# One-head attention layers written out, three turns in flight, and the output bias as a K=3 bfloat16 product

## The chip, the cores and the metric

The kernel runs on one core of one Trainium2 chip. The metric is the device time in microseconds (us) of one launch. The engines are called PE (matrix products and transposes), DVE (vector), ACT (scalar), POOL and SP (which only issues loads here).

## The reference, cut to what matters

Eight layers follow each other: four of attention against a context, four of feed-forward work, each added to the running x of 32 batches x 128 tokens x 128 features. Two of the attention layers have one head, and these are the ones that the change rewrites:

```python
# layer 0: q = layernorm(x), k = v = context (32, 120, 128)
kp = k @ Wk.T;  vp = v @ Wv.T + bv;  qp = q @ Wq.T + bq
probs = softmax(qp @ kp^T / sqrt(128));  x += (probs @ vp) @ Wo.T + bo
# layer 1: query = layernorm(x), key = value = context
k_proj = key @ W_k.T + b_k
scores = query @ k_proj^T + log(cell_mask) + log(seq_mask)
x += (softmax(scores) @ value) @ W_o.T + b_o
```

## The kernel before, in words

Everything is float32. `one_head` (line 285) is called twice: for layer 0 (`masked` False) and for layer 1 (`masked` True). A turn is four batches, 512 tokens, and there are eight turns. For one turn the work is, with the bank that PE writes:

- the tokens are normalised (DVE, L416), turned by four PE transposes (L521, bank 0) and copied by ACT (`xnT`, L390);
- PE multiplies the context by Wk (K, L525, bank 6); DVE copies it (`kT`, L435; with the bias in layer 1, L432);
- only in layer 0: V (L530, bank 7), copied with its bias by DVE (L438), and Q (L491, bank 1), copied with its bias by ACT (`qT`, L398); layer 1 loads the values instead;
- scores (L512, bank 2); in layer 1 DVE adds the logarithm of the mask (L448); DVE takes the maximum (L452) and changes its sign (L454); ACT does four exp with sums (L383); DVE takes the reciprocal (L424) and normalises (`Pn`, L426);
- PE turns the probabilities (L485, bank 4), ACT copies them (`PT`, L394), PE multiplies them by V (PV, L501, bank 5), ACT copies the result (`OT`, L402);
- the output in bank 3: first the bias, a product of a row of ones and the row `bo` (K=1, L545), then four products by Wo added to it (L550); DVE adds the bank to X (L458) and takes the statistics for the next layer (L463). In layer 0 DVE also makes a part of layer 1's mask in each turn (L565, L567).

Each engine runs a list of its own and waits on semaphores. `slots` (L340) writes a first slot, a hardware loop of three rounds of two slots, and two last slots. In slot s stand the first part of turn s (up to the scores) and the second part of turn s - 1 (from exp to the output), so two turns are in flight. The `Tally` class turns a turn number into a semaphore value; engines credit semaphores at the start. SP loads the context of a turn when K or V of two turns earlier has been computed, and in layer 0 one expert's weights behind it; in layer 1 the values, when PV of two turns earlier is done.

Of the kernel before, what the change touches and what calls it, by code (L numbers as in the profile page):

```python
# [284 lines left out]
def one_head(c, n, masked, scale):  # L285
# [8 lines left out]
    with ExitStack() as ctx:  # L294
# [5 lines left out]
        def sem(name):  # L300
            return take(f"{n}_{name}")

        xn, xnT = sb("xn", [S, QUAD, D]), sb("xnT", [D, TOK])
        ctxT = sb("ctxT", [D, 2, WK])
        qT = xnT if masked else sb("qT", [D, TOK])
        kT = sb("kT", [D, WK])
# [5 lines left out]
        sums, rcp = sb("sums", [S, QUAD]), sb("rcp", [S, QUAD])  # L312
        log_mask = c.wide[:, 0:B * KEYS]
        shifted, rooted = sem("shifted"), sem("rooted")

        ctx_in = [Tally(sem(f"ctx_in{k}"), 16) for k in range(2)]
        val_in = [Tally(sem(f"val_in{k}"), 16) for k in range(2)]
        normed = Tally(sem("normed"), QUAD)
        turned = Tally(sem("turned"), 1, 1)
        xnT_made = Tally(sem("xnT_made"), 1, 1)  # L320
        q_done, q_made = Tally(sem("q_done"), 1, 1), Tally(sem("q_made"), 1, 1)
        k_done, k_made = Tally(sem("k_done"), 1, 2), Tally(sem("k_made"), 1, 1)
        v_done, v_made = Tally(sem("v_done"), 1, 2), Tally(sem("v_made"), 1, 1)
        s_done = Tally(sem("s_done"), 1, 1)
        s_read = Tally(sem("s_read"), 1, 1)
        maxed = Tally(sem("maxed"), 1)
        exped = Tally(sem("exped"), 1, 1)
        scaled = Tally(sem("scaled"), 1, 1)
        p_turned = Tally(sem("p_turned"), 1, 1)
        pT_made = Tally(sem("pT_made"), 1, 1)  # L330
        pv_done = Tally(sem("pv_done"), 1, 2)
        oT_made = Tally(sem("oT_made"), 1, 1)
        o_done = Tally(sem("o_done"), 1, 1)
        added = Tally(sem("added"), 1, 1)
        summed = Tally(sem("summed"), 1)
        topped = Tally(sem("topped"), 1)
        block = ctx.enter_context(nc.Block())
        bank = c.bank

        def slots(eng, slot, first=None):  # L340

            if first:
                first(0)
            slot(0, 0, True, True, False)
            with eng.Fori(0, (TURNS - 2) // 2) as j:
                slot(j * 2 + 1, 1, True, True, True)
                slot(j * 2 + 2, 0, True, True, True)
            slot(TURNS - 1, 1, False, True, True)
            slot(TURNS, 0, False, False, True)

        @block.sync
        def _(sp):
            with sp.Fori(0, TURNS // 2) as j:
                for k in range(2):
                    turn = j * 2 + k
                    read = k_done if masked else v_done
                    sp.wait_ge(read.sem, read.at(turn, -2))
                    sp.dma_start(ctxT[:, k, :], c.ins["ctxT"][:, bass.ds(turn * WK, WK)]).then_inc(ctx_in[k].sem, 16)
                    if masked:
                        sp.wait_ge(pv_done.sem, pv_done.at(turn, -2))  # L360
                        sp.dma_start(V[:, k, :, :], c.ins["ctx"][:, bass.ds(turn * QUAD, QUAD), :]).then_inc(val_in[k].sem, 16)
                    else:
                        load_expert(c, sp, turn)
            if not masked:
                sp.wait_ge(c.rest_in, 16)

        @block.scalar
        def _(act):
            rstd_on_scalar(c, act, shifted, rooted)
            if not masked:  # L370
                act.wait_ge(ctx_in[0].sem, 16)
                mask_loads(c, act)
            for t in (xnT_made, exped, pT_made, oT_made) + (() if masked else (q_made,)):
                act.sem_inc(t.sem, t.credit)

            def slot(s, parity, norms, scores, output):
                last = s - 1
                if output:
                    act.wait_ge(maxed.sem, maxed.at(last, 0))
                    act.wait_ge(scaled.sem, scaled.at(last, -1))  # L380
                    for b in range(QUAD):
                        src = scored if masked else bank[2]
                        done = nc.scalar.activation(P[:, b, :], src[:, b * KEYS:(b + 1) * KEYS], ACT.Exp, scale=scale,  # L383
                                                    bias=neg_max[:, b:b + 1], accum_out=sums[:, b:b + 1])
                    done.then_inc(exped.sem, 1)
                if scores:
                    act.wait_ge(turned.sem, turned.at(s, 0))
                    read = s_done if masked else q_done
                    act.wait_ge(read.sem, read.at(s, -1))
                    nc.scalar.activation(xnT[:, :], bank[0][:, :], ACT.Copy).then_inc(xnT_made.sem, 1)  # L390
                if output:
                    act.wait_ge(p_turned.sem, p_turned.at(last, 0))
                    act.wait_ge(pv_done.sem, pv_done.at(last, -1))
                    nc.scalar.activation(PT[:, :], bank[4][0:KEYS, :], ACT.Copy).then_inc(pT_made.sem, 1)  # L394
                if scores and not masked:
                    act.wait_ge(q_done.sem, q_done.at(s, 0))
                    act.wait_ge(s_done.sem, s_done.at(s, -1))
                    nc.scalar.activation(qT[:, :], bank[1][:, :], ACT.Identity, bias=c.w("L0_bq")).then_inc(q_made.sem, 1)  # L398
                if output:
                    act.wait_ge(pv_done.sem, pv_done.at(last, 0))  # L400
                    act.wait_ge(o_done.sem, o_done.at(last, -1))
                    nc.scalar.activation(OT[:, :], bank[5][:, :], ACT.Copy).then_inc(oT_made.sem, 1)  # L402

            slots(act, slot)

        @block.vector
        def _(dve):
            rstd_on_vector(c, dve, shifted, rooted)
            for t in (scaled, added, k_made) + ((s_read,) if masked else (v_made,)):
                dve.sem_inc(t.sem, t.credit)  # L410

            def norm(turn):
                dve.wait_ge(turned.sem, turned.at(turn, -1))
                for b in range(QUAD):
                    at = turn * QUAD + b
                    nc.vector.tensor_scalar(xn[:, b, :], c.X[:, bass.ds(at, 1), :], c.stat[:, bass.ds(at, 1), 0],  # L416
                                            c.rstd[:, bass.ds(at, 1)], ALU.subtract, ALU.mult).then_inc(normed.sem, 1)

            def slot(s, parity, norms, scores, output):
                last = s - 1  # L420
                if output:
                    dve.wait_ge(exped.sem, exped.at(last, 0))
                    dve.wait_ge(p_turned.sem, p_turned.at(last, -1))
                    nc.vector.reciprocal(rcp[:, :], sums[:, :]).then_inc(summed.sem, 1)  # L424
                    dve.wait_ge(summed.sem, summed.at(last, 0))
                    nc.vector.tensor_tensor(Pn[:, :, :], P[:, :, :], rcp[:, :].unsqueeze(2).broadcast_to([S, QUAD, KEYS]),  # L426
                                            ALU.mult).then_inc(scaled.sem, 1)
                if scores:
                    dve.wait_ge(k_done.sem, k_done.at(s, 0))
                    dve.wait_ge(s_done.sem, s_done.at(s, -1))  # L430
                    if masked:
                        nc.vector.tensor_scalar(kT[:, :], bank[6][:, 0:WK], c.w("L1_bk"), None, ALU.add  # L432
                                                ).then_inc(k_made.sem, 1)
                    else:
                        nc.vector.tensor_copy(kT[:, :], bank[6][:, 0:WK]).then_inc(k_made.sem, 1)  # L435
                        dve.wait_ge(v_done.sem, v_done.at(s, 0))
                        dve.wait_ge(pv_done.sem, pv_done.at(s, -2))
                        nc.vector.tensor_tensor(V[:, parity, :, :], bank[7][0:KEYS, :].rearrange("k (b d) -> k b d", b=QUAD),  # L438
                                                c.w("L0_bv", KEYS).unsqueeze(1).broadcast_to([KEYS, QUAD, D]), ALU.add
                                                ).then_inc(v_made.sem, 1)  # L440
                if norms:
                    norm(s + 1)
# [2130 lines left out]
```

## Time and profile before

| | us |
|---|---|
| median of 3 runs (2041.92 to 2054.04) | 2046.86 |
| the profiled execution | 2045.05 |
| its span, first to last instruction | 2043.2 |

| stage (us from the span's start) | length | PE busy | DVE busy | ACT busy | clock |
|---|---|---|---|---|---|
| opening, 0 to 13.0 | 13.0 | 0.00 | 7.67 | 2.81 | - |
| one head, layer 0, 13.0 to 104.8 | 91.8 | 67.77 | 50.49 | 35.70 | 0.93 |
| experts, 104.8 to 664.2 | 559.4 | 530.07 | 442.56 | 316.32 | 0.96 |
| one head, layer 1, 664.2 to 779.8 | 115.6 | 89.39 | 46.57 | 31.95 | 0.53 |
| the rest, 779.8 to 2043.2 | 1263.4 | 933.20 | 937.86 | 803.27 | 0.85 |

The clock is the granted clock of PE as a share of 2.4 GHz; 0.50 is 1.2 GHz. PE's weight loads are counted apart (PEld) and overlap its products.

### The profile page before, as it was taken

What the parts mean: (1) busy time and instruction counts of PE and PEld (TensorE: products, weight loads), DVE (VectorE), ACT (ScalarE), POOL (GpSimd) and SP (SyncE); (2) the same over time, 40 slices, a digit from 0 to 9 for tenths busy, and PEclk for the clock granted to TensorE, in tenths of its full rate; (3) what the DMA queues carried; (4) which work ended last, traced back from release to release, by engine and by line L of the source; (5) the groups of instructions that cost most, each with busy time, mean ns of one, the idle gap of its engine ahead of it and who ended that gap; (6) DMA issues with size and microseconds to landing.
All of it is one profiled execution on the core that took longest, in us unless ns stands there. A gap on an engine that the chain in (4) does not pass through costs nothing. (4 is left out here: it accounts for less than half of the span.)

```text
span 2043.2 us, 48123 instructions
## 1 busy us (share of the span) xinstructions
PE 1620.4 (79%) x17107; PEld 1046.2 (51%) x17114; DVE 1485.1 (73%) x3617; ACT 1190.0 (58%) x2306; POOL 148.2 (7%) x164
## 2 busy tenths in 40 slices
PE   5759999999999786408999989995169849999555
PEld 4546666666665553104566546663158625665323
DVE  5577778787787436887777679985469776666678
ACT  3365555555555323874777667773168736666376
POOL 0000000000000000000000000003746600000000
PEclk9959999999999555759999989996579979999755
DMA  7119900000000100000003000000122230000000
GB/s 250 41 28 199 179 1 0 0 0 0 0 0 0 54 24 0 1 0 11 12 12 94 2 2 3 3 3 20 53 67 76 59 103 11 12 12 2 1 11 31
DMA packets 74968, 70.21 MB, mean 34 GB/s; under 512 B 8672, under 2 KB 65890, under 8 KB 74411
## 3 DMA queue, kind: packets, MB, share of 16 engines
q1 hardware_dynamic: 70063, 57.47, 11.9%
q0 software_dynamic: 4544, 8.47, 1.3%
q8 instruction: 110, 1.80, 0.4%
q10 hardware_dynamic: 192, 1.98, 0.3%
q14 instruction: 59, 0.48, 0.1%
HBM read 40.16 MB, written 28.66 MB: 34 GB/s over the span
## 5 line engine op out<-in xcount | busy, mean ns | idle before, releaser
L931 PE MATMUL banks<-E_XT,arena 128*128 (+1 forms) x1536 | 375.1, 381 | 7.8 <-ACTq L851 7.8
L861 ACT ACTIVATE E_H<-E_h 128x512 f16<-128x512 f32 x256 | 161.3, 630 | 225.2 <-DVE E_h L889 225.2
L889 DVE SCALAR_TENSOR_TENSOR E_h<-banks,E_act_out 128x512 f32<-128x512 f32 x256 | 176.1, 688 | 108.5 <-ACT E_act_out L870 101.6
L951 PEld LDWEIGHTS banks<-arena,E_H 128*128 128x128 f16 x3072 | 188.7, 98 | 73.6 <-DVE E_H L895 28.5
L951 PE MATMUL banks<-arena,E_H 128*128 128x128 f16 x3072 | 213.4, 219 | 7.7 <-DVE E_H L895 7.6
L931 PEld LDWEIGHTS banks<-E_XT,arena 128*128 128x128 f16 x1536 | 140.1, 98 | 130.9 <-ACTq L851 7.9
L1992 DVE TENSOR_REDUCE X_neg_max<-banks 128x8 f32<-128x960 f32 x128 | 148.0, 1156 | 46.3 <-PE banks L2173 45.9
L895 DVE SCALAR_TENSOR_TENSOR E_H<-E_h,E_H 128x512 f16<-128x512 f32 x256 | 174.3, 681 | 0.0
L870 ACT ACTIVATE E_act_out<-banks 128x512 f32<-128x512 f32 x256 | 148.3, 579 | 0.1
L1899 ACT ACTIVATE X_PT<-banks 120x1024 f32<-120x1024 f32 x64 | 65.5, 1024 | 56.2 <-PE banks L2192 56.2
L1645 PE MATMUL banks<-wide,G_WT_down 128*128 128x512 f32 x48 | 23.8, 638 | 80.2 <-DVE wide L1600 80.2
L2211 PE MATMUL banks<-X_PT,X_V 120*32 120x128 f32 x2048 | 82.9, 280 | 2.2 <-ACT X_negT L1888 1.3
L1085 POOL DMA_INDIRECT results<-wide,E_xt x78 | 79.8, 1023 | 63.4 <-ACT wide L1147 44.3
L1896 ACT ACTIVATE X_PT<-banks,X_shut_by_key 120x1024 f32<-120x1024 f32 x64 | 71.3, 1114 | 18.3 <-PE banks L2192 16.3
L1992 DVE TENSOR_REDUCE F_neg_max<-banks 128x8 f32<-128x1024 f32 x64 | 77.8, 1216 | 0.7 <-PE banks L2173 0.7
L2100 PE MATMUL banks<-X_halves,small 128*128 128x480 f16 (+1 forms) x256 | 71.8, 379 | 3.4 <-DVE X_halves L1955 3.2
L913 DVE SCALAR_TENSOR_TENSOR X<-banks,E_tmp,X 128x128 f32 (+1 forms) x256 | 71.7, 342 | 1.1 <-PE banks L951 1.1
L1899 ACT ACTIVATE F_PT<-banks 128x1024 f32<-128x1024 f32 x64 | 66.0, 1031 | 8.2 <-PE banks L2192 8.0
L2127 PE MATMUL banks<-small,X_OT 128*128 128x128 f32 x256 | 53.9, 292 | 17.5 <-ACT X_OT L1904 16.8
L2231 PE MATMUL banks<-ident 128*128 128x512 bf16 x108 | 34.3, 418 | 38.0 <-PEq L144 38.0
L1131 ACT ACTIVATE E_g<-banks,small 128x256 f32<-128x256 f32 x156 | 61.6, 498 | 0.1
L458 DVE TENSOR_TENSOR X<-X,banks 128x512 f32 (+1 forms) x16 | 11.0, 688 | 67.8 <-PE banks L550 67.8
(406 smaller groups left out, 3700.8 us busy)
## 6 DMA issues: line engine op xcount, KB each, us to landing
by_expert<-wide SPq DMA_DIRECT2D x1, 16770.0 KB, 97.5
E_xt<-by_expert SPq DMA_DIRECT2D x39, 130.0 KB, 2.2
wide<-results SPq DMA_DIRECT2D x8, 512.0 KB, 5.0
L_ctxT<-in_ctxT SPq DMA_DIRECT2D x16, 240.0 KB, 2.6
X_ctxT<-in_ctxT SPq DMA_DIRECT2D x16, 240.0 KB, 2.6
X<-in_x SPq DMA_DIRECT2D x4, 512.0 KB, 4.8
arena<-in_L_ffn_w_gate SPq DMA_DIRECT2D x8, 256.0 KB, 3.1
arena<-in_L_ffn_w_up SPq DMA_DIRECT2D x8, 256.0 KB, 3.8
```

Source lines behind the costliest of these rows:

```text
L861: nc.scalar.activation(H[:, u % 2, 0, :], h[:, u % 2, :], ACT.Copy, scale=H_UP).then_inc(h_high.sem, 1)
L870: nc.scalar.activation(act_out[:, t % 2, :], c.bank[t % 2][:, :], ACT.Silu, scale=1 / (X_UP * W_UP)).then_inc(acted.sem, 1)
L889: nc.vector.scalar_tensor_tensor(out=h[:, t % 2, :], in0=c.bank[2 + t % 2][:, :], scalar=1 / (X_UP * W_UP), in1=act_out[:, t % 2, :], op0= ...
L895: nc.vector.scalar_tensor_tensor(out=H[:, u % 2, 1, :], in0=h[:, u % 2, :], scalar=H_UP, in1=H[:, u % 2, 0, :], op0=ALU.mult, op1=ALU.subtract
L913: last = nc.vector.scalar_tensor_tensor(out=Xb, in0=c.bank[6 + e % 2][:, b * D:(b + 1) * D], scalar=factor[:, bass.ds(first + b, 1), e % E ...
L931: last = nc.tensor.matmul(bank[:, :], W[:, e, w_part, at:at + 128], XT[:, x_part, bass.ds(turn.i * TOK, TOK)], start=(k == 0), stop=(k == 2))
L951: last = nc.tensor.matmul(c.bank[6 + e % 2][:, b * D:(b + 1) * D], H[:, u % 2, h_part, b * S:(b + 1) * S], W[:, e % E, w_part, D_COLS + f ...
L1085: nc.gpsimd.indirect_dma_start(c.results, bass.IndirectOffsetOnAxis(xt[:, t % XBUF, k, D:D + 1].bitcast(I32), 0), y[:, t % 2, k, :], None, ...
L1899: nc.scalar.activation(PT[:, u % 2, :], ST_BANKS[0:NK, :], ACT.Exp).then_inc(exped.sem, 1)
L1992: nc.vector.tensor_reduce(neg_max[:, :], by_head.rearrange("q i (g k) -> q i g k", g=GROUPS), AX.X, ALU.max, negate=True).then_inc(maxed.s ...
L2100: last = nc.tensor.matmul(dst[:, 0:width], spread[:, 2 * k + half, g, :], halves[:, k, half, 0:width], start=(half == 0), stop=(half == 1))
L2211: last = nc.tensor.matmul(OT_BANK[32 * g:32 * g + 32, i * S:(i + 1) * S], V[:, slot.place(u), b, GROUPS * slot.rows(u, i)[0] + g, :], PT[: ...
```

## The change

Both layers are written out step by step, without a loop, and the semaphores count plain turn numbers. In step s three turns are in flight: the first part of turn s, the scores, maximum, exp and `Pn` of turn s - 1, and turned probabilities, PV and output of turn s - 2; DVE's addition to X is that of turn s - 3. `xnT` gets a second buffer. The copy of K moves from DVE to ACT. The bias is split at the start of the layer into three bfloat16 rows (`bo_parts`, made by seven linked DVE instructions on three partitions), and its product has K=3 in bfloat16. Loads are issued in the same order as before. `mask_for_layer1` and `load_expert` take plain slices. The code, cut to the order of a step:

In DVE's set-up, the rows of the bias:

```diff
+        bo_work, bo_rest, bo_parts = sb("bo_work", [3, 3, D], BF16), sb("bo_rest", [3, D]), sb("bo_parts", [3, D], BF16)
...
+                for k in (1, 2):
+                    setup.link(v.scalar_tensor_tensor(out=bo_parts[:, :], in0=parts[:, k, :], scalar=row[k],
+                                                      in1=bo_parts[:, :], op0=ALU.mult, op1=ALU.add))
...
+            norm(0)
+            output_bias()
+            for s in range(TURNS + 3):
```

ACT, one step:

```diff
+            for s in range(TURNS + 2):
+                t = s - 2
...
+                    nc.scalar.activation(PT[:, :], P_T[0:KEYS, :], ACT.Copy).then_inc(pT_made, 1)
+                t = s
...
+                    nc.scalar.activation(xnT[:, t % 2, :], X_T[:, :], ACT.Copy).then_inc(xnT_made, 1)
+                t = s - 1
...
+                        done = nc.scalar.activation(P[:, b, :], src[:, b * KEYS:(b + 1) * KEYS], ACT.Exp, scale=scale,
...
+                t = s - 2
...
+                    nc.scalar.activation(OT[:, :], PV[:, :], ACT.Copy).then_inc(oT_made, 1)
+                t = s
...
+                        nc.scalar.activation(kT[:, :], K_BANK[:, 0:WK], ACT.Copy).then_inc(kT_made, 1)
...
+                        nc.scalar.activation(qT[:, :], Q_BANK[:, :], ACT.Identity, bias=c.w("L0_bq")).then_inc(q_made, 1)
```

PE, one step:

```diff
+            for s in range(TURNS + 2):
+                t = s - 2
...
+                        done = nc.tensor.transpose(P_T[0:KEYS, b * S:(b + 1) * S], Pn[:, b, :], c.w("ident"))
...
+                t = s - 1
...
+                        done = nc.tensor.matmul(SCORES[:, b * KEYS:(b + 1) * KEYS], query, kT[:, b * KEYS:(b + 1) * KEYS],
...
+                t = s
...
+                        done = nc.tensor.transpose(X_T[:, b * S:(b + 1) * S], xn[:, b, :], c.w("ident"))
...
+                t = s - 2
...
+                        done = nc.tensor.matmul(PV[:, b * S:(b + 1) * S], V[:, t % 2, b, :], PT[:, b * S:(b + 1) * S],
...
+                t = s
...
+                    nc.tensor.matmul(K_BANK[:, 0:WK], c.w(n + "_wk"), ctxT[:, t % 2, :], start=True, stop=True).then_inc(k_done, 1)
...
+                t = s - 2
...
-                    nc.tensor.matmul(bank[3][:, :].rearrange("p (b d) -> p b d", b=QUAD), c.ones_row[:, :],
-                                     c.w(n + "_bo", 1).unsqueeze(1).broadcast_to([1, QUAD, D]), start=True, stop=False,
...
+                    nc.tensor.matmul(RESULT.rearrange("p (b d) -> p b d", b=QUAD), c.ones16[0:3, :],
+                                     bo_parts[:, :].unsqueeze(1).broadcast_to([3, QUAD, D]), start=True, stop=False,
...
+                        done = nc.tensor.matmul(RESULT[:, b * D:(b + 1) * D], OT[:, b * S:(b + 1) * S], c.w(n + "_wo"),
```

DVE's step is: addition to X of turn s - 3; masking, maximum and sign of turn s - 1; normalising of turn s + 1; statistics of turn s - 3; reciprocal and `Pn` of turn s - 1; in layer 0 the copy of V of turn s and the mask part of turn s - 3. V and Q of layer 0 stand between K and the bias on PE.

## Rows read from the trace of the kernel before

**Rows 1.** Windows, one turn of each layer: stretch, length, busy us by engine, PEclk.
```profile
46.23:55.62 9.39, 7.69 (x46) 5.54 (x46) 6.15 (x18) 3.96 (x12) 0.00 (x0) 1.00 0.34 101
703.91:717.16 13.25, 11.42 (x36) 7.84 (x37) 5.55 (x16) 3.29 (x11) 0.00 (x0) 0.50 0.12 37
```
**Rows 2.** Timeline, one turn of layer 0: start, length, engine, line, idle before.
```profile
46.23 0.65 PE L485 MATMUL banks<-small,L_Pn 128*120 128x128 f32 x4 [1.89 <-DVE L_Pn L426]
...
46.71 1.02 PE L491 MATMUL banks<-L_xnT,small 128*128 128x512 f32 x2
...
47.58 1.15 PE L501 MATMUL banks<-L_PT,L_V 120*128 120x128 f32 x8
...
48.56 1.11 PE L512 MATMUL banks<-L_kT,L_qT 128*128 128x120 f32 x8
48.76 0.60 ACT L402 ACTIVATE L_OT<-banks 128x512 f32<-128x512 f32 x1 [0.30 <-PE banks L501]
...
49.60 1.12 PE L545 MATMUL banks<-small,ones_row 1*128 1x512 f32 x2
49.70 0.66 DVE L452 TENSOR_REDUCE L_greatest<-banks 128x4 f32<-128x480 f32 x1 [1.35 <-PE banks L512]
...
50.60 0.36 ACT L383 ACTIVATE L_P<-banks,L_neg_max 128x120 f32<-128x120 f32 x1 [1.24 <-DVE L_neg_max L454]
...
50.65 1.16 PE L550 MATMUL banks<-small,L_OT 128*128 128x128 f32 x8
...
51.64 0.60 PE L521 MATMUL banks<-small,L_xn 128*128 128x128 f32 x4
51.87 0.22 ACT L383 ACTIVATION_READ_ACCUMULATOR L_P<-banks,L_neg_max 128x1 f32 x1
51.97 0.69 DVE L458 TENSOR_TENSOR X<-X,banks 128x512 f32 x1 [1.40 <-PE banks L550]
```
**Rows 3.** Groups by line: 950 to 1000 (a later layer), then layer 0; busy us, mean ns.
```profile
L2161 PE MATMUL banks<-wide,ones 1*128 1x480 bf16 x24 | 4.9, 405 | 0.8 <-DVE X_QS L2055 0.8
L2026 DVE SCALAR_TENSOR_TENSOR X_bo_parts<-X_bo_work,small,X_bo_parts 3x128 bf16<-3x128 bf16 x2 | 0.7, 338 | 0.1
...
L383 ACT ACT_TABLE_LOAD x3 | 3.8, 1283 | 0.1
```
**Rows 4.** Timeline: first turned probabilities, a first Pn, and each layer's last addition.
```profile
27.25 0.65 PE L485 MATMUL banks<-small,L_Pn 128*120 128x128 f32 x4
...
100.94 0.69 DVE L458 TENSOR_TENSOR X<-X,banks 128x512 f32<-128x512 f32 x1 [7.97 <-PE banks L550]
...
676.50 0.66 DVE L426 TENSOR_TENSOR L_Pn<-L_P,L_rcp 128x480 f32<-128x480 f32 x1
...
777.27 0.69 DVE L458 TENSOR_TENSOR X<-X,banks 128x512 f32<-128x512 f32 x1 [7.97 <-PE banks L550]
```
**Rows 5.** Timeline, scores and masking in layer 1 at full clock.
```profile
691.13 1.12 PE L512 MATMUL banks<-L_kT,L_xnT 128*128 128x120 f32 x8 [1.14 <-issue]
...
692.41 0.66 DVE L448 TENSOR_TENSOR L_scored<-banks,wide 128x480 f32<-128x480 f32 x1 [0.35 <-PE banks L512]
```
**Rows 6.** Windows, PE busy and PEclk in single stretches of both layers.
```profile
686.40:689.90 3.50, 3.50 (x12) 2.12 (x10) 1.91 (x7) 0.60 (x1) 0.00 (x0) 0.50 0.06 21
689.90:693.20 3.30, 1.65 (x13) 1.35 (x12) 2.91 (x8) 0.47 (x1) 0.00 (x0) 1.00 0.02 5
...
62.00:65.40 3.40, 1.53 (x12) 1.12 (x11) 2.88 (x10) 0.35 (x1) 0.00 (x0) 1.00 0.23 54
```
**Rows 7.** DMA: issues of layers 1 and 0 (us to landing), code fetch 950 to 1170.
```profile
L_V<-in_ctx SPq DMA_DIRECT2D x8, 240.0 KB, 3.0
...
small<-in_small SPq DMA_DIRECT2D x1, 1957.5 KB, 11.8
...
q8 instruction: 27, 0.44, 0.9%
```

More of the change, by code:

```diff
@@ L301, in sem @@
             return take(f"{n}_{name}")
[L303 to L306, printed above, removed]
+        xn, xnT = sb("xn", [S, QUAD, D]), sb("xnT", [D, 2, TOK])
+        ctxT, kT = sb("ctxT", [D, 2, WK]), sb("kT", [D, WK])
+        qT = None if masked else sb("qT", [D, TOK])
         V = sb("V", [KEYS, 2, QUAD, D])
@@ L329, in one_head @@
[L329 to L336, printed above, removed]
-        block = ctx.enter_context(nc.Block())
[L338 to L349, printed above, removed]
+        ctx_in, val_in = [sem(f"ctx_in{k}") for k in range(2)], [sem(f"val_in{k}") for k in range(2)]
@@ L351, in _, with runs @@
+        o_done, added, bo_made = sem("o_done"), sem("added"), sem("bo_made")
+        block = ctx.enter_context(nc.Block())
+        X_T, Q_BANK, SCORES, RESULT, P_T, PV, K_BANK, V_BANK = c.bank
+        def runs(t):
+            return 0 <= t < TURNS
         @block.sync
         def _(sp):
[L353 to L363, printed above, removed]
+            for t in range(TURNS):
+                k = t % 2
+                if t >= 2:
+                    sp.wait_ge(k_done if masked else v_done, t - 1)
+                sp.dma_start(ctxT[:, k, :], c.ins["ctxT"][:, t * WK:(t + 1) * WK]).then_inc(ctx_in[k], 16)
+                if masked:
+                    if t >= 2:
+                        sp.wait_ge(pv_done, t - 1)
+                    sp.dma_start(V[:, k, :, :], c.ins["ctx"][:, t * QUAD:(t + 1) * QUAD, :]).then_inc(val_in[k], 16)
+                else:
+                    load_expert(c, sp, t)
@@ L381, in slot @@
                     for b in range(QUAD):
-                        src = scored if masked else bank[2]
+                        src = scored if masked else SCORES
                         done = nc.scalar.activation(P[:, b, :], src[:, b * KEYS:(b + 1) * KEYS], ACT.Exp, scale=scale,
                                                     bias=neg_max[:, b:b + 1], accum_out=sums[:, b:b + 1])
[L385 to L404, printed above, removed]
+                    done.then_inc(exped, 1)
+                t = s - 2
+                if runs(t):
+                    act.wait_ge(pv_done, t + 1)
+                    if t:
+                        act.wait_ge(o_done, t)
+                    nc.scalar.activation(OT[:, :], PV[:, :], ACT.Copy).then_inc(oT_made, 1)
@@ L406, in _ @@
         @block.vector
         def _(dve):
+            v = nc.vector
             rstd_on_vector(c, dve, shifted, rooted)
[L409 to L417, printed above, removed]
@@ L533, in slot @@
[L533 to L550 removed]
+                    done.then_inc(pv_done, 1)
```

275 lines of the change are left out of this document (138 added, 137 removed).

## The prediction

> **What bounds the kernel now.** I read the table of stages first: the two one-head layers fill 13.0 to 104.8 us and 664.2 to 779.8 us, and the change touches nothing else. Then I read the busy time of one turn in each layer, then the timeline of that turn, and last what ended the idle time in it.
>
> In layer 0 a turn takes 9.39 us. PE is busy for 7.69 of it, DVE for 6.15, ACT for 3.96, and the granted clock is 1.00 (2.4 GHz) [rows 1]. No engine is full, so the turn is set by a round trip. The reader is to see the wait of 1.89 us on the row of the turned probabilities: PE waits until DVE has normalised them, and DVE could not, because exp of that turn began only after scores, maximum and the slot's change, and the addition to X, the statistics and the masks stand ahead on DVE [rows 2]. The bias is a K=1 float32 product of two passes: 1.12 us, 1.05 from its start to that of the output product [rows 2].
>
> In layer 1 a turn takes 13.25 us, PE is busy for 11.42, and the clock is 0.50 (1.2 GHz) [rows 1]. There PE is the bound, because it runs at half speed.
>
> **The change, part by part.** I write T for the start of a step's first product on PE.
>
> *Bias product.* The K=3 bfloat16 product does not stand in the trace of these layers. The nearest row is a K=1 bfloat16 product of 480 columns, 4.9 us for 24, so 0.20 us each [rows 3]. From below the cost is that; from above it is the float32 product's 1.05, if three rows in one pass should cost as much as one row in two. I take 0.20 at full clock and 0.41 at half, since it is the same kind of product with nearly the same columns. The parts of the bias need seven DVE links once per layer; the same code in a later layer costs at most 0.338 us a link [rows 3], so up to 2.4 us. They stand behind the first normalising, when DVE would wait for PE; layer 0's and layer 1's first products hide them. Without that cover the cost is 2.4 us per layer, and below nothing it cannot be.
>
> *Layer 0 steps.* PE's work in a turn stays but for the bias: 7.69 - 1.05 + 0.20 = 6.84 us. Is any chain longer? Transposes to scores 0.48, scores to maximum 1.14, maximum to exp 0.90, four exp 1.49 (50.60 to 52.09) [rows 2]: exp of the middle turn ends at T + 4.0 if nothing is ahead of it on ACT; two copies of 0.60 (turned probabilities, turned tokens) are, but they end by T + 2.7, so it is T + 4.2. Its Pn (0.66, after a reciprocal) is then ready near T + 5.4, before PE's next step at T + 6.84. The 1.89 us wait goes. The output's copy ends at T + 4.9, before PE reaches the output product near T + 5.8. DVE had 6.15 us in a turn [rows 1] and loses the kT copy (some 0.6, as the copy of 48.76), so 5.5. ACT gains it: 4.6. The kT and qT copies now stand on ACT behind exp and the output's copy; what is queued behind them is the next step's copy of turned probabilities, wanted only at T + 7.5. So PE's 6.84 is what is late next. The ends for the step are the old turn less wait and bias, 9.39 - 1.89 - 0.85 = 6.65, and the old turn less the wait alone, 7.50.
>
> *Layer 0, start and end.* Before, the first turned probabilities began at 27.25 [rows 4]. Now the table load of exp (1.283 us [rows 3]) stands behind a copy of turned tokens instead of in a gap, so I add 1.35: step 2 begins at 28.6. The two other loads of the three go; they fell into ACT's idle time, so they give nothing back. Steps 2 to 7: 6 x 6.84 = 41.0, to 69.6. Step 8 has no K, V and Q, so its chain decides: 0.48 + 1.14 + 0.90 + 1.49 + 0.66 (a 0.60 copy and 0.06 of handover) + 0.99 (output product to the next product) = 5.66, to 75.3. Step 9: transposes to PV 1.35, PV to copy 1.18, copy 0.66, output product to the addition 1.32 [rows 2] = 4.51, to 79.8. The last addition was at 100.94 [rows 4]: 21.1 us earlier; I take 1 off for a tail partly at half clock: **20**.
>
> *Layer 1 steps.* At 1.2 GHz: 11.42 - 2.00 + 0.41 = 9.8 us of PE work [rows 1, 3] (2.00 for the old bias: twice layer 0's 1.05, less overlap). At 2.4 GHz PE's work is about 5, and the chain decides: 0.48 + 1.28 (scores to the masking) + 0.69 (masking 0.66 and a handover) + 0.90 + 1.49 + 0.66 + 0.99 = 6.49 us [rows 2, 5].
>
> Which clock? Before, layer 1's clock was up only for moments: once after a stretch, 686.4 to 689.9, in which PE had no gap (3.50 of 3.50), and it fell again after one with 1.65 busy of 3.30 [rows 6]. At half clock the new step has no gap at all, so it should rise in step 2. At full clock it has one gap of about 1.5 us in 6.49. Layer 0 held 1.00 through stretches such as 62.0 to 65.4, with 1.53 busy of 3.40 [rows 6]. So I take 2.4 GHz from step 3 on.
>
> The Trainium skill, "TensorE: Matmul & The Clock Gate", section "Part 4: PE-mode transpose", says that a transpose does not count as work for the clock in the way a product does. The rows agree that the stretch that lost the clock held transposes and an idle part, but they don't separate the two. By that rule the new step, with eight transposes next to its gap, would lose the clock again and again; what that gives is the first rival below.
>
> *Layer 1, start and end.* Before, Pn of turn 0 began at 676.50 [rows 4]; the table load behind the copy adds 1.3, and 0.7 from Pn to the transposes gives 678.5 for step 2. That step is partly at half clock, 8 us, to 686.5. Steps 3 to 8: 6 x 6.49 = 38.9, to 725.4. Step 9 as in layer 0, 4.5 plus 1: 730.9. The last addition was at 777.27 [rows 4]: **46.4** us earlier.
>
> *Queues.* In layer 1 SP waits for PV of turn t - 2 before it loads the values of turn t, and the context of turn t + 1 is queued behind that. PV ends near T + 2.9, the two issues and a landing of 3.0 [rows 7] take it to T + 6.8, and K of the next step starts at T + 9.4: hidden by 2.6 us, and each us beyond that is one on the path. In layer 0 SP waits for V two steps back, some 11 us ahead of K. POOL has no part.
>
> *Written out.* Loop control goes; between turns the timeline shows no stall for it, so I count nothing. Against it stands code fetch, the last rival.
>
> *Sum.* 20 + 46.4 = 66.4. The profiled execution took 2045.05 us (span 2043.2), so 1978.7; the median of the runs, 2046.86, lies 1.8 higher, so I forecast **1980 us**. With both tails at full clock it is 1977, with layer 0 steps of 7.5 and 2.4 us for each layer's bias parts 1988.
>
> **Rivals.**
> 1. *The clock comes and goes in layer 1* (chance 0.24). For: the stretch that fell had half of its time busy, and the new gap of 1.5 us can make such a one. Against: layer 0 held. If half of the steps run at 9.8, six steps cost 6 x 1.65 = 10 more: 1990.
> 2. *Layer 1 stays at 1.2 GHz* (0.13). For: it did for nearly all of its 115 us, with PE 86% busy. Against: the 3.5 us without a gap raised it. Then 678.5 + 7 x 9.8 = 747.1, and a tail of 6.8 (4.5 and some 2.3 for products and transposes twice as long): 753.9, 23.4 earlier. 2046.86 - 20 - 23.4 = 2003.
> 3. *Code fetch* (slower, 0.03). Straight-line code is fetched in blocks of 16 KB. A later stage fetched 27 of them on PE's queue in 220 us without a visible stall [rows 7], which speaks against it. For it: layer 0's first 20 us run while the loads of weights saturate the DMA engines, where a landing took 11.8 us [rows 7]. PE needs some 3 to 4 blocks per layer, ACT and DVE as many between them. Six such stalls on the path cost 70.8 us and eat the 66.4; that is where it turns slower: from some 11 of them, 130 us, it would read 2110.
> 4. *The order holds, but buffers are too few* (0.05). P, Pn, PT, OT and each bank exist once; only xnT, ctxT and V twice. If a wait for a buffer to be read makes layer 0 steps 8.5 and layer 1 steps 9.8, the sum is 20 - 10 + 23 = 33: 2014. I found none such: each reader named by a wait ends over 0.7 us ahead.
>
> **How the numbers follow.** The forecast has 0.55. Less than 0.5%, about 10 us, can't be told from no change. All cases but the third are faster by more: 0.97, of which I move 0.02 to no change for what I have overlooked. The forecast's own range is 1973 to 1988; runs scatter by some 5 us on either side. To hold 8 in 10 the range takes in rivals 1 and 2: 1971 to 2004.
>
> **What would show it.** Layer 0: turned probabilities start every 6.8 us without a wait on Pn; its last addition starts near 81. Layer 1: clock near 1.0 from its third step, steps of 6.5, and the last wait ahead of the output product is for the copy of PV's result. The bias shows at 0.2 us. Wrong would be: clock 0.5 in layer 1 with steps of 9.8; a PE wait on kT or qT; PE idle with no releaser shown, for code fetch.

## The result and the profile after

The changed kernel takes **1971.49 us** (median of 4 runs, 1966.78 to 1977.71); the kernel before, beside it, 2047.03 (4 runs). The ratio is 0.9624 (95%: 0.9604 to 0.9645). 0.9624 x 2046.86 is 1969.9: faster, as forecast, but 10 us below the forecast of 1980 and 1.1 below its range. The profiled execution took 1966.78 (span 1965.0).

The two layers, as windows of the trace after (columns as in [rows 1]):

```profile
11.80:79.10 67.30, 55.73 (x360) 42.66 (x360) 47.66 (x146) 36.75 (x108) 0.00 (x0) 1.00 0.48 165
...
638.50:706.10 67.60, 48.04 (x280) 37.05 (x280) 42.02 (x130) 33.97 (x100) 0.00 (x0) 0.83 0.19 59
```

The 91.8 us of layer 0 were counted from 13.0; from the table load of the square root at 11.78, where the window after begins too, they are 93.0. These 93.0 became 67.3, and the 115.6 of layer 1 became 67.6. The experts between take 559.40 in both. One step of each layer, which answers to [rows 1]:

```profile
39.34:45.94 6.60, 6.60 (x48) 5.18 (x46) 5.38 (x16) 4.20 (x13) 0.00 (x0) 1.00 0.52 151
671.89:678.15 6.26, 4.94 (x38) 3.94 (x37) 4.70 (x14) 3.84 (x12) 0.00 (x0) 1.00 0.26 80
```

Layer 0 has PE busy for all of its 6.60 us; layer 1 has the clock at 1.00, and PE is busy for 4.94 of 6.26. The rows of the timeline that answer to [rows 4]: first turned probabilities and last addition, layer 0, then layer 1.

```profile
26.09 0.65 PE L476 MATMUL banks<-small,L_Pn 128*120 128x128 f32 x4 [1.84 <-DVE L_Pn L452]
...
75.50 0.69 DVE L424 TENSOR_TENSOR X<-X,banks 128x512 f32<-128x512 f32 x1 [1.78 <-PE banks L538]
...
652.18 0.73 PE L476 MATMUL banks<-small,L_Pn 128*120 128x128 f32 x4 [2.93 <-DVE L_Pn L452]
...
703.44 0.69 DVE L424 TENSOR_TENSOR X<-X,banks 128x512 f32<-128x512 f32 x1 [4.73 <-PE banks L538]
```

The last addition of layer 0 is 25.4 us earlier than in [rows 4] (forecast 20), that of layer 1 73.8 (66.4). The rest of the 78.2 us between the two spans, 4.4, lies in stages that are the same code: in a second profiled execution of the changed kernel (below) the stretch from layer 1's last addition to the end is 1269.5 us, here it is 1261.6, and before it was 1265.9. So that part is scatter.

### The profile page after: what moved, and what is told of

Its sections match the earlier page's. It is cut to its first block and busy times, and to the rows that moved or that the text cites. A ratio compares the mean times of both kernels' runs of the same rounds, so it can differ in the third digit from the quotient of the medians.

```text
span 1965.0 us, 47525 instructions
## 1 busy us (share of the span) xinstructions
PE 1564.3 (80%) x17091; PEld 1013.5 (52%) x17098; DVE 1476.6 (75%) x3615; ACT 1191.9 (61%) x2318; POOL 148.8 (8%) x164
## 5 line engine op out<-in xcount | busy, mean ns | idle before, releaser
L1329 PE MATMUL banks<-E_H,arena 128*128 128x256 f16 x468 | 58.8, 274 | 2.5 <-DVE E_H L1249 0.9
## 6 DMA issues: line engine op xcount, KB each, us to landing
by_expert<-wide SPq DMA_DIRECT2D x1, 16770.0 KB, 95.5
```

## The experiments

All are read by the same few numbers from the trace: a step of layer 0 (start of turned probabilities to the next), the start of layer 0's last addition, layer 1's steps (from its second turned probabilities to its last), and layer 1's length from the table load of the square root to its last addition. A layer's tail is the stretch from its last turned probabilities to its last addition. Each ratio is to runs of the kernel before beside it; the edits are shown in short.

| kernel | layer 0 step | last addition | layer 1 steps | layer 1 length | time, median | ratio to before |
|---|---|---|---|---|---|---|
| before | 9.4 to 9.6 | 100.94 | 10.4 to 13.8 | 113.0 | 2047 | 1 |
| bias alone | 8.6 to 8.9 | 94.45 | 9.2 to 11.6 | 94.4 | 2021.3 | 0.988 |
| DVE written out | 8.80 | 99.72 | 8.7 to 12.5 | 96.6 | 2026.4 | 0.991 |
| all written out | 8.80 | 94.66 | 8.7 to 12.5 | 95.5 | 2020.6 | 0.988 |
| written out and bias | 8.07 | 88.81 | 8.4 to 10.2 | 84.7 | 2007.3 | 0.981 |
| changed, old bias | 7.34 | 83.49 | 6.26, last 7.1 | 64.7 | 1979.0 | 0.967 |
| changed | 6.60 | 75.50 | 6.26 | 64.9 | 1971.5 | 0.962 |
| changed, second time | 6.60 | 75.70 | 6.26 | 62.4 | 1970.3 | 0.964 |
| changed, and OT's copy on DVE | 6.60 | 80.13 | 5.74 | 62.5 | 1966.5 | 0.961 |
| changed, and early exp | 6.60 | 75.80 | 6.26, last 6.4 | 64.0 | 1974.4 | 0.965 |
| changed, and three parts | 6.60 | 77.08 | 5.74 | 58.1 | 1965.0 | 0.961 |
| the same, PE kept busy in layer 0 too | 6.60 | 74.87 | 5.74 | 57.2 | 1964.2 | 0.961 |

The intervals of the ratios are 0.002 to 0.005 to either side.

**What each part is worth.** The old bias in the changed kernel (and no `output_bias`):

```diff
-nc.tensor.matmul(RESULT..., c.ones16[0:3, :], bo_parts..., start=True, stop=False)
+nc.tensor.matmul(RESULT..., c.ones_row[:, :], c.w(n + "_bo", 1)..., start=True, stop=False)
```

> The changed kernel with the old bias, a K=1 float32 product, in both layers (no bias parts, no seven links). Theory: layer 0 is bound by PE, so each step grows by the difference of the two products, 1.05 - 0.31 = 0.74 us, to 7.34; eight steps with a bias give 5.9 us. In layer 1 the product fits into the 1.7 us in which PE waits for the copy of PV's result, so its step stays at 6.26 us at a granted clock of 1.00. Sum: about 6 us over the changed kernel, 1977 to 1978. Rival: layer 1's clock depends on the kind of the bias product; then it falls again, steps of 10 us and more, 20 us and more over the changed kernel, 1992 or later.

1978.95 (ratio 0.9671, 0.9631 to 0.9711), 7.5 over the changed kernel. Layer 0's step is 7.34, and layer 1's stays 6.26 at full clock until its last step (7.13): the rival is out. Of the 8.0 us by which layer 0's last addition comes later, 3.1 lie in its tail, whose clock was 0.53 here and 1.00 in the changed kernel; 0.7 of these 3.1 are the longer bias product, so some 2.4 are the clock's.

The new bias in the kernel before (the same edit the other way):

> The kernel before with the K=3 bfloat16 bias alone (its parts made behind the first normalising); order and loops as before. Theory: the bias stands on the path of both layers' turns. Layer 0 turns go from 9.39 to 8.65, 6 us in all; layer 1 stays at 1.2 GHz, turns go from 13.25 to 11.65, 13 us in all: 2028. Rival: the long float32 product kept layer 1's clock down; without it the clock rises to 1.00 there, turns of about 8.5 us, 38 + 6 us: 2003.

2021.34 (0.9879, 0.9833 to 0.9925): between the two. Layer 0 gives 6.5 us as expected, layer 1 18.6, more than the 13, because the clock now comes and goes there instead of staying low: 0.72 from its second turned probabilities to its last, against 0.53 before.

The loops of the kernel before written out, with its order of turns and its bias:

```diff
-with eng.Fori(0, (TURNS - 2) // 2) as j:
+for j in range((TURNS - 2) // 2):
-eng.wait_ge(tally.sem, tally.at(turn, n))   # credits given at the start
+if tally.at(turn, n) > tally.credit: eng.wait_ge(tally.sem, tally.at(turn, n) - tally.credit)
```

> The kernel before with its own order of turns and its float32 bias, but the loops of the one-head layers written out and without the credits: SP's first two loads wait for nothing. Theory: being written out is worth something at layer 0's start alone, because the context of turn 1 is then issued some 2 us earlier, well ahead of the cell mask, and the product K(1) no longer waits for it: the first turned probabilities start at 25 to 26 us in place of 27.25, turns stay at 9.39 and 13.25: 2044 to 2045. What was forecast: nothing, 2047. Rival: loop control costs in every pair of turns, some 0.5 us each on the path: 2040.

2020.60 (0.9877, 0.9834 to 0.9919): all three expected times were too long, and the third, loop control, was nearest in kind. Each turn of layer 0 is 0.59 us shorter, and in layer 1 the clock rises now and then (0.73 over the same stretch).

Both together, the order as before:

> The kernel before with both other parts of the change: loops of the one-head layers written out and the K=3 bfloat16 bias, but its own order of turns (two in flight). Theory: layer 0's turn is 8.80 - 0.74 = 8.06 us; in layer 1 the two parts together still leave a round trip of some 8 us at full clock with PE idle for over 2 us of it, so its clock comes and goes, turns of 8 to 11: 2005 to 2010. What the changed kernel has below that, 35 us, is then the order of turns. Rival: without the long bias and the loops the clock already holds in layer 1, turns of 7.9: last addition near 730, 1990 or below, and the order is worth 20 us or less.

2007.25 (0.9812, 0.9784 to 0.9840), as the theory said. In the old order layer 1's clock still falls (0.86 over the same stretch). What the changed kernel has below this, 36 us, is its order of turns, with the second buffer of `xnT` and the copy of K on ACT that came with it: 13 of them in layer 0 and 20 in layer 1.

**Where the loop cost lies.** DVE's part alone written out:

```diff
-slots(dve, slot, norm)
+norm(0)
+for s in range(TURNS + 1):
+    slot(s, s % 2, s < TURNS - 1, s < TURNS, s > 0)
```

> The kernel before with DVE's part of the one-head layers alone written out; PE, ACT and SP loop as before. Theory: the 0.59 us by which layer 0's turn fell when all loops were written out (9.39 to 8.80) is spent on DVE between the addition to X and the reciprocal, since that is the chain to Pn; layer 0 turns take 8.8 us here too, 4 us less in layer 0, and layer 1's clock may rise more often, up to 15 us more. Rival: it is spent in the loop control of PE or ACT: turns stay at 9.3 to 9.4.

2026.35 (0.9911, 0.9882 to 0.9939); layer 0's step is 8.80, as with all loops written out. Its last addition comes only 1.2 us earlier, because its start was late in this execution (30.26: the second K, turn 1's, waited 3.38 us for its context); most of the gain is layer 1's, where the clock is 0.72. The rows on DVE before (that ahead of them is in [rows 2]: addition at 51.97) and then with DVE written out:

```profile
50.40 0.17 DVE L454 TENSOR_SCALAR L_neg_max<-L_greatest 128x4 f32<-128x4 f32 x1
...
52.92 0.99 DVE L463 BATCH_NORM_STATS2 stats<-X  x4 [0.26 <-DVE X L458]
...
54.38 0.41 DVE L567 TENSOR_SCALAR wide<-wide  x1 [0.16 <-DVE wide L565]
54.70 0.17 DVE L424 RECIPROCAL L_rcp<-L_sums 128x4 f32<-128x4 f32 x1
```

```profile
53.42 0.69 DVE L458 TENSOR_TENSOR X<-X,banks 128x512 f32<-128x512 f32 x1 [1.28 <-PE banks L552]
54.15 0.87 DVE L463 BATCH_NORM_STATS2 stats<-X 128x6 f32<-128x128 f32 x4
...
55.36 0.41 DVE L569 TENSOR_SCALAR wide<-wide 128x480 f32<-128x480 f32 x1
55.69 0.17 DVE L424 RECIPROCAL L_rcp<-L_sums 128x4 f32<-128x4 f32 x1
```

From the addition to the reciprocal it is 2.73 us in the loop and 2.27 without; four statistics at addresses from a register take 0.99 against 0.87, and they begin 0.26 after the addition against none. The addition itself waited 1.40 against 1.28. That is 0.58 of the 0.59, spread over waits and addresses, and no row of it looks like a stall. The edit takes out one thing more: behind two waits the loop also counted up a semaphore (`wait_apart`, L460 and L566), and the statistics (0.26 late) and the second mask row (0.16) stand right behind these. The sign of the maximum, behind a plain wait in the same loop and at a constant address, began 0.04 after the maximum (49.70 and 0.66 to 50.40). DVE's four credits ahead of its first normalising cost 0.41 us (below), so a count may be some 0.1 of either delay (an estimate); how they divide between counting and register addresses, no run separates.

**Layer 0's start.** First SP's loads in the changed kernel in a loop again, with the credit:

```diff
-for t in range(TURNS):
-    if t >= 2: sp.wait_ge(v_done, t - 1)
+with sp.Fori(0, TURNS // 2) as j:
+    sp.wait_ge(v_done, t + 1)          # PE gives a credit of 2
```

> The changed kernel, but SP loads layer 0's contexts and experts in a loop again, with the wait for PE's credit ahead of each context, as the kernel before does. Theory: the context of turn 1 is issued beside the cell mask again, K(1) waits for it, and the first turned probabilities start near 28.3 us in place of 26.1; later steps stay at 6.6 us: 2.0 to 2.5 us over the changed kernel, 1974. Rival: the early start comes from the order on ACT and PE, not from the loads: 26.1 us stays, 1971.5.

1970.60 (0.9635): the start is at 26.79, not 28.3. That is no difference: in the seven profiled executions whose layer 0 is the changed kernel's (its own two and the five with a widened gap in layer 1, below) it lies between 26.04 and 27.07. But the edit did not bring back what it was to bring back: turn 1's context was issued at 14.51, 0.75 us ahead of the cell mask (15.26), where the kernel before has 0.19 (15.41 and 15.60), and the second K did not wait. So this run leaves the loads open. Looking again at the trace of before, PE's very first product there waits for something else:

```profile
16.57 1.12 PE L521 MATMUL banks<-small,L_xn 128*128 128x128 f32 x4 [16.57 <-ACTq L374]
...
25.33 1.07 PE L525 MATMUL banks<-L_ctxT,small 128*128 128x480 f32 x2 [1.11 <-DMA L_ctxT<-in_ctxT]
```

L374 is the line on which ACT gives its credits, behind the loads of the masks. So in the kernel before ACT's credits were put first:

```diff
+for t in (xnT_made, exped, pT_made, oT_made, q_made): act.sem_inc(t.sem, t.credit)
 rstd_on_scalar(c, act, shifted, rooted)
 mask_loads(c, act)
-for t in (xnT_made, exped, pT_made, oT_made, q_made): act.sem_inc(t.sem, t.credit)
```

> The kernel before with one line moved: ACT gives its credits at the head of each one-head layer, ahead of the square root and of the loads of the masks, in place of behind them. Theory: in the kernel before PE's first transposes of layer 0 wait until 16.57 us for the credit that stands behind the mask loads on ACT, although their tokens are ready from 14.7; moved, they start near 14.7, the first turned probabilities near 25.4 in place of 27.25, and turns stay at 9.39 us because the loops stay: some 2 us under the kernel before. Rival: the masks' landing or the loads of SP set the start; then it stays at 16.5 and 27.25.

2048.38 (1.0016, 0.9996 to 1.0037): no gain. PE starts 1.8 us earlier and loses it all to the load of turn 1's context:

```profile
14.75 1.15 PE L521 MATMUL banks<-small,L_xn 128*128 128x128 f32 x4 [14.75 <-DVE L_xn L416]
...
25.23 1.53 PE L525 MATMUL banks<-L_ctxT,small 128*128 128x480 f32 x2 [2.90 <-DMA L_ctxT<-in_ctxT]
...
28.26 1.03 PE L485 MATMUL banks<-small,L_Pn 128*120 128x128 f32 x4
```

Both edits together:

```diff
+for t in (xnT_made, exped, pT_made, oT_made, q_made): act.sem_inc(t.sem, t.credit)   # first
-with sp.Fori(0, TURNS // 2) as j:
-    sp.wait_ge(read.sem, read.at(turn, -2))
+for j in range(TURNS // 2):
+    if j: sp.wait_ge(read.sem, read.at(turn, -2))
```

> The kernel before with ACT's credits at the head of the one-head layers and SP's loads written out, the first two without a wait; all other loops stay. Theory: both conditions together give layer 0's early start, where neither alone does: the first transposes start near 14.7 us, K(1) waits for no load, the first turned probabilities start near 25.5 in place of 27.25; turns stay at 9.39: about 2 us less than the kernel before. Rival: the start needs the loops of the other engines written out too; it stays at 27 or later.

```profile
14.92 1.15 PE L523 MATMUL banks<-small,L_xn 128*128 128x128 f32 x4 [14.92 <-DVE L_xn L418]
...
22.48 0.97 PE L527 MATMUL banks<-L_ctxT,small 128*128 128x480 f32 x2
...
25.68 0.65 PE L487 MATMUL banks<-small,L_Pn 128*120 128x128 f32 x4 [1.35 <-DVE L_Pn L428]
```

2043.26 (0.9982, 0.9961 to 1.0004). The second K waits for nothing, and the turned probabilities start at 25.68, 1.6 us earlier; the two other kernels in the old order whose loads and credits were written out start at 25.57 and 25.68, the four with the loads in the loop (credits first among them) at 27.25 to 30.26. So the credit holds up PE's first product, and the context of turn 1 the second K. In the kernels in which it did, that context was issued at 15.2 to 15.8, only 0.2 to 0.3 us ahead of the 1920 KB of the cell mask; that it is the mask, and not the experts' weights issued around it, is not shown. The loads alone were not tried in the kernel before; by the 10.8 us from the first product to the turned probabilities here, a first product at 16.57 would give 27.3, no gain (an estimate). In the whole time the 1.6 us do not stand clear of the scatter.

**The table load.** An exp of one row behind the square root:

```diff
 rstd_on_scalar(c, act, shifted, rooted)
+nc.scalar.activation(early[:, :], c.ones_row[:, :], ACT.Exp)
```

> The changed kernel with one exp of a single row that feeds nothing, issued on ACT right behind the square root of each one-head layer, so that the table of exp is loaded there. Theory: in the changed kernel the table load of 1.28 us stands on the path at the start of both layers (between the maximum and exp); early, it falls into ACT's idle time: the first turned probabilities start 1.2 us earlier in either layer, 2.4 us less than the changed kernel, 1969. Rival: something else is as late (the copies, PE's own order): under 0.5 us in either layer.

1974.38 (0.9654, 0.9622 to 0.9687): no gain that the time shows. In layer 1 the first turned probabilities come 12.5 us after the stage's start against 13.7, so 1.2 are won. In layer 0 they start at 26.38, within the 26.04 to 27.07 of the same layer without the edit: in this execution PE's clock rose later, and V and Q of turn 0 took 1.91 each against 1.35 and 1.02. Whether that follows from the edit is open.

**What holds layer 1's clock.** In the changed kernel PE stands idle for 1.32 us of each step. A copy on ACT that feeds nothing widens that:

```diff
+nc.scalar.activation(idle[:, :], c.small[:, 0:3 * WK], ACT.Copy)
 nc.scalar.activation(OT[:, :], PV[:, :], ACT.Copy).then_inc(oT_made, 1)
```

> The changed kernel with one more copy of 1440 columns on ACT in layer 1, between exp and the copy of PV's result, in each step; it feeds nothing. It widens the gap in which PE waits for that copy from some 1.3 us to some 2.8 us: a step at full clock then takes 6.26 + 1.5 = 7.8 us with PE busy for about 4.9 of it. Theory: what decides layer 1's clock is how long PE stands idle in a step; with 2.8 us idle of 7.8 the clock comes and goes as it did in the first rival of the prediction: granted clock of the layer 0.6 to 0.8, steps between 7.8 and 10, 15 to 25 us over the changed kernel. Rival: once up, the clock stays up in such steps: 1.00, all steps 7.8, 12 us over.

and then PE gets something to do in the gap, behind the bias product:

```diff
+for k in range(12):
+    nc.tensor.transpose(Q_BANK[:, k % 4 * S:(k % 4 + 1) * S], c.w("ident"), c.w("ident"))
```

> The kernel with the widened gap in layer 1, and twelve transposes of 128x128 that feed nothing issued on PE behind the bias product, inside the gap: about 1.7 us of PE work in it. Theory A: PE's busy time decides, whatever the instruction; then the clock holds at 1.00 from the third step, steps of 7.8 us, 12 us over the changed kernel. Theory B: transposes do not count for the clock; then it comes and goes as in the kernel with the empty gap, and its time is the same as that one's.

or instead

```diff
+for k in range(2):
+    nc.tensor.matmul(Q_BANK[:, :], c.w("ident"), c.small[:, 0:512], start=True, stop=True)
```

> The kernel with the widened gap in layer 1, and two float32 products of 512 columns that feed nothing issued on PE behind the bias product, inside the gap: about 1.9 us of PE work. By theory A and by theory B alike the clock holds at 1.00 from the third step, steps of 7.8 us, 12 us over the changed kernel. If the clock falls here too, it is not PE's idle time in the gap that decides.

Five of layer 1's steps in each, as windows: empty gap, twelve transposes, products.

```profile
660.07:702.49 42.42, 30.78 (x178) 25.77 (x177) 22.57 (x66) 25.66 (x65) 0.00 (x0) 0.84 0.16 53
```

```profile
660.10:697.85 37.75, 31.98 (x237) 26.14 (x236) 22.57 (x66) 25.68 (x65) 0.00 (x0) 1.00 0.19 60
```

```profile
660.82:698.57 37.75, 34.26 (x198) 23.07 (x197) 22.59 (x66) 25.67 (x65) 0.00 (x0) 1.00 0.19 60
```

With the gap empty (PE idle for 1.9 to 2.6 us) the clock comes and goes and these steps take 8.2 to 8.8; filled either way it is 1.00 and every step takes 7.55. The times are 1987.51, 1987.13 and 1979.14, of two runs each, and the two of the transposes lie 8 us apart. So it was run again with sixteen transposes (`range(16)`), which leave PE idle for 0.73 us, as the products do (0.70), beside the empty gap:

> The widened gap in layer 1 filled with sixteen transposes that feed nothing, some 2.0 us, so that PE stands idle in it for as long as beside the two products (0.7 us). If transposes count for the clock as products do, layer 1's steps are 7.55 us at a granted clock of 1.00 and the time is that of the gap filled with products, 1979 (ratio 0.967). If they don't count, steps of 8 to 9 us as in the empty gap, 1987 (0.971).

> The widened, empty gap in layer 1 once more, on the same chip as the gap with sixteen transposes: clock 0.8 to 0.85 in layer 1's steps, some of 7.9 and some of 8.8 us, 1987 (ratio 0.971).

```profile
661.10:698.92 37.82, 34.17 (x258) 28.32 (x257) 22.59 (x66) 25.76 (x65) 0.00 (x0) 1.00 0.20 60
```

```profile
661.50:702.15 40.65, 27.94 (x178) 22.93 (x176) 22.59 (x66) 25.75 (x65) 0.00 (x0) 0.92 0.18 55
```

1983.67 (0.9688, 0.9663 to 0.9714) and 1986.37 (0.9701, 0.9676 to 0.9727), six runs each. In both profiled executions with transposes the clock held, in both with the empty gap it did not; the times can't tell the two apart, since the 3 to 5 us that it costs in five steps is no more than what executions differ by.

**A better version.** Layer 1's step is now a chain through exp and then the copy of PV's result, which stands behind exp on ACT. On DVE it can be made earlier:

```diff
 v.tensor_scalar(neg_max[:, :], greatest[:, :], -scale, None, ALU.mult).then_inc(maxed, 1)
+v.tensor_copy(OT[:, :], PV[:, :]).then_inc(oT_made, 1)     # layer 1; the statistics go behind Pn
```

> The changed kernel, but in layer 1 the copy of PV's result is made on DVE right after the negated maximum, in place of on ACT behind exp, and the statistics stand behind Pn. Theory: layer 1's step of 6.26 us is the chain scores, masking, maximum, exp, copy of PV's result, output product, turned probabilities; with the copy beside exp the output product runs early and Pn decides: steps of 5.8 us, PE's gap 0.8, some 3 us less than the changed kernel, 1968 to 1969. Rival: DVE, then with some 5.9 us of work in a step, becomes the bound or delays Pn: steps of 6.2 or longer, no gain.

1966.54 (0.9605, 0.9572 to 0.9638). Steps are 5.74, as expected; layer 0's tail lost the clock in this execution and took 2.3 us more. With the early exp and PE kept busy in two gaps of layer 1:

```diff
+keep_busy({2: 10}.get(s, 0))       # ahead of the wait for Pn
+keep_busy({TURNS: 12}.get(s, 0))   # ahead of the wait for the copy of PV's result
```

> The changed kernel with three things: layer 1's copy of PV's result on DVE, the early exp in both layers, and transposes that feed nothing in two gaps of PE in layer 1 (10 ahead of the first turned probabilities, 12 ahead of the output product of the last step with scores). Theory: 3 us from the shorter step, 2.4 from the tables, and 1 to 3 because the clock is up in layer 1's second step and in its tail: 6 to 8 us less than the changed kernel, 1964. Rival: the parts share one slack, or the added transposes delay PE: under 3 us less.

1965.00 (0.9606, 0.9580 to 0.9631), layer 1 58.1 us long. Layer 0's tail had lost its clock again (0.53), and layer 1's, in spite of its twelve transposes, ran at 0.77 and took 5.4 us. So the last version has the second edit in both layers, and was run beside the changed kernel:

> The changed kernel once more, as the base for the version with added parts on the same chip: 1971, ratio to the kernel before 0.962.

> The changed kernel with layer 1's copy of PV's result on DVE, the early exp, and transposes that feed nothing in PE's gaps: 10 ahead of layer 1's first turned probabilities and 12 in the last step with scores of both layers. Theory: layer 1's steps take 5.74 us from the second on and its stretch is 6 to 7 us shorter; layer 0's tail keeps the clock at 1.00 (4.3 us from the last step to the last addition, against 6.3 where it fell): 6 to 8 us less than the changed kernel on the same chip, 1964. Rival: the tail's clock does not follow from the gap, or the gain is lost in the scatter of the untouched stages: under 3 us less.

1964.15 (five runs, 1961.73 to 1965.44) against 1970.29 (1966.58 to 1972.45): 6.1 us less, and no run of one lies among the other's. Both tails have the clock at 1.00 in the profiled execution. Its layer 1, six steps from the second turned probabilities on:

```profile
656.81:691.26 34.45, 30.58 (x217) 24.44 (x217) 29.06 (x79) 19.02 (x64) 0.00 (x0) 1.00 0.21 67
```

Six steps of 5.74, and the tail from 691.26 to the addition at 695.74 takes 4.5 us.

## Why the prediction was right, and where it was wrong

The mechanism held: no wait on `Pn` in layer 0's steps, PE as its bound, layer 1's clock up from the third step, and the copy of PV's result as the last wait there. Neither clock rival came true in the steps of the changed kernel, no wait shows code fetch, and no step waits for a buffer to be read; PE's waits on `qT` and on `kT`, named as signs of being wrong, came once each, 0.8 us at the first scores of a layer. What failed is the step **"Written out. Loop control goes; between turns the timeline shows no stall for it, so I count nothing"**, and with it the base of layer 0's start, "27.25": of the 7.4 us by which the two layers came out earlier than forecast (73.8 in place of 66.4), some 2.8 belong to it, 2.1 at layer 0's start and 0.7 in layer 1's steps. The next is the sum of PE's work in layer 0, 1.4. What is left of the 10 us beyond these layers is scatter. By terms, in us:

| term | forecast | measured | difference |
|---|---|---|---|
| layer 0: first turned probabilities | 28.6 | 26.09 | 2.5 |
| its six steps | 41.0 | 39.65 | 1.4 |
| steps 8 and 9 | 10.17 | 9.76 | 0.4 |
| allowance for its tail | 1 | 0 | 1.0 |
| layer 1: stage start to turned probabilities | 14.3 | 13.7 | 0.6 |
| step 2 | 8 | 7.2 | 0.8 |
| six steps | 38.9 | 37.54 | 1.4 |
| step 9 and tail | 5.5 | 6.52 | -1.0 |

*Start.* The 27.25 held two waits that exist only because of loop and credits: PE's first product for a credit behind the mask loads, and the second K for a load that the credit had delayed. I took the row as a base and did not ask what had set it. Without these two waits, credits and loads first, the row is 25.68, 1.6 earlier. The first product is another 0.5 earlier (14.38 against 14.92): DVE's own credits, four counts ahead of the first normalising, are gone too. Before, then after:

```profile
14.34 1.11 DVE L416 TENSOR_SCALAR L_xn<-X,stat,rstd 128x128 f32<-128x128 f32 x4 [0.44 <-DVE rstd L212]
```

```profile
13.97 1.11 DVE L401 TENSOR_SCALAR L_xn<-X,stat,rstd 128x128 f32<-128x128 f32 x4
```

From the first product to the turned probabilities, with the table load on the path, it is 11.7 us against 10.8 in the kernel with credits and loads first: 0.9 where I forecast 1.35. One execution of this start differs from the next by up to 1 us.

*Steps.* I took PE's 7.69 us of work [rows 1] and swapped the bias. But that sum holds products that nothing follows at once: V ran 1.04 to its end ahead of the wait, while with a product behind it the next starts after 0.87. With the old bias in the new order the same work takes 7.34, so 0.35 too much; against that the new bias takes 0.31 from its start to the next product, where I took 0.20:

```profile
36.20 1.04 PE L520 MATMUL banks<-small,L_ctxT 128*120 128x128 f32 x8
...
37.07 1.02 PE L526 MATMUL banks<-L_xnT,small 128*128 128x512 f32 x2
...
38.03 0.39 PE L533 MATMUL banks<-L_bo_parts,ones 3*128 3x512 bf16 x1
...
38.34 1.16 PE L538 MATMUL banks<-small,L_OT 128*128 128x128 f32 x8
```

The group of the eight bias products, layer 0:

```profile
L533 PE MATMUL banks<-L_bo_parts,ones 3*128 3x512 bf16 x8 | 3.1, 384 | 0.0
```

In layer 1 the chain was right link by link but for scores to masking, 1.28 [rows 5], now 1.09, and turned probabilities to scores, 0.48, now 0.43:

```profile
678.15 0.60 PE L476 MATMUL banks<-small,L_Pn 128*120 128x128 f32 x4
678.58 1.05 PE L486 MATMUL banks<-L_kT,L_xnT 128*128 128x120 f32 x8
...
679.67 0.66 DVE L432 TENSOR_TENSOR L_scored<-banks,wide 128x480 f32<-128x480 f32 x1 [0.64 <-PE banks L486]
...
682.78 0.57 ACT L378 ACTIVATE L_OT<-banks 128x512 f32<-128x512 f32 x1
...
683.41 1.16 PE L538 MATMUL banks<-small,L_OT 128*128 128x128 f32 x8 [1.32 <-ACT L_OT L378]
```

The masking was addressed by a register in the loop. With the loops written out, in the old order and at full clock, it follows the scores by 1.16:

```profile
682.88 1.12 PE L511 MATMUL banks<-L_kT,L_xnT 128*128 128x120 f32 x8 [0.86 <-issue]
...
684.04 0.66 DVE L449 TENSOR_TENSOR L_scored<-banks,wide 128x480 f32<-128x480 f32 x1 [0.24 <-PE banks L511]
```

With DVE alone written out it is 1.15 to 1.16 too. So 0.12 of the 0.19 is DVE's loop, 0.7 us in six steps, and the other 0.07 is the scores' own length, 1.05 against 1.12.

*Tails.* I gave either tail 1 us for a fall of the clock. Layer 0's kept it here and lost it in three of the versions above (the old bias, OT's copy on DVE, three parts), two of them with the same layer 0 steps; layer 1's lost it in one execution of the changed kernel and kept it in the other (last steps as windows of the two):

```profile
696.92:703.44 6.52, 5.65 (x23) 4.21 (x21) 1.56 (x5) 1.19 (x2) 0.00 (x0) 0.51 0.01 3
```

```profile
696.83:701.16 4.33, 3.23 (x23) 2.38 (x21) 1.57 (x6) 1.19 (x2) 0.00 (x0) 1.00 0.02 4
```

So that term is 0 or 2.2 by the execution, and the 1 was a fair mean; that the two tails' errors cancel in the table is luck of this execution. (With both tails at full clock the prediction's sum gives 1978.5, not the 1977 it states.) What it hangs on beyond the gap before it is open.

*The first rival* had beside it the Trainium skill, "TensorE: Matmul & The Clock Gate", section "Part 4: PE-mode transpose", by which a transpose does not count as PE-busy for the clock the same way as a product. The traces here disagree, one execution of each kernel: in the widened gap twelve or sixteen transposes kept 1.00 where the empty gap had 0.84 and 0.92.

The copy of K on ACT was not tried by itself; PE waited for it once, 0.8 us at layer 1's first scores.

## What to carry to other kernels

Before a row of the old trace becomes the base of a forecast, ask what released it: a first instruction can hang on a set-up line (a credit, a load queued ahead) that the change removes without naming it. A loop's cost need not show as a stall; it can lie in somewhat longer waits and instructions on the engine that closes the round trip (0.59 us in each turn here), so compare the same instructions inside and outside a loop. Where a clock rises and falls with idle time, parts don't add: the bias was worth 26 us in the old order and 7.5 in the new one, where the fall of one tail's clock took some 2.4 in the profiled execution.

## What the runs showed of the hardware that was not expected

- On DVE four statistics at register addresses took 0.99 us against 0.87 at constant ones, and began 0.26 us behind the addition that they wait for instead of at once. The addition of the mask to the scores, at a register address, began 1.28 us after the scores, 1.16 at a constant one.
- A context of 240 KB issued 0.2 to 0.3 us ahead of a 1920 KB load kept the second K waiting until 25.2 to 27.1 us; issued at 13.6, 1.7 us ahead, as in the changed kernel, it was there when PE came to it at 21.5.
- In a gap of PE, transposes that fed nothing kept the granted clock at 1.00 over five steps, as products did; with the gap empty it was 0.84 and 0.92.
